# Graph attention on one core: mask by a comparison on VectorE, slope's product on ScalarE, minimum on VectorE, the row's extreme as one more column

## What was changed

The mask is made by VectorE (`is_le` against 0) in `scores`, no longer by ScalarE. `z` gets one more column, in which the row's minimum is put by the sum; the slope's product is one ScalarE activation for each half of the columns (scale 0.2, bias `s1 * (0.2 - 1)`) into `bow`, and it treats that column too. The minimum of `bow` and `z` is a plain two-operand operation on VectorE, and one scalar step makes the exponential's bias from the extra column. GpSimd does nothing in this stage any more. Each `acc` takes a PSUM allocation of 512 columns, of which 256 are used. The semaphores are renamed to fit, and the reciprocal waits for the exponential of its tile.

```diff
@@ -349 @@
...
@@ -364,21 +362,21 @@
     inv_done = core.sem("ga_inv_done")
     added = core.sem("ga_added")
     G = len(GROUPS)
-    HALVES = slice(0, NP // 2), slice(NP // 2, N)
+    HALVES = slice(0, NP // 2), slice(NP // 2, N + 1)
     first = [sum(GROUPS[:g]) for g in range(G)]
     with Stage(core) as st:
         adj = [st.sb(f"ga_adj{s}", [P, NP]) for s in range(2)]
-        z = [st.sb(f"ga_z{s}", [P, N]) for s in range(2)]
+
+        z = [st.sb(f"ga_z{s}", [P, NP]) for s in range(2)]
+        bow = st.sb("ga_bow", [P, NP])
         E = [st.sb(f"ga_E{s}", [P, NP]) for s in range(2)]
-        leak = st.sb("ga_leak", [P, N])
-        slope, one = st.sb("ga_slope", [P, 1]), st.sb("ga_one", [P, 1])
         Phi = [st.sb(f"ga_Phi{g}", [P, max(GROUPS), P], F32R) for g in range(2)]
         Plo = [st.sb(f"ga_Plo{g}", [P, max(GROUPS), P], F32R) for g in range(2)]
-        MX, MS, ML, NM, SUM, INV = range(6)
-        top = st.sb("ga_top", [P, 6, 2])
-        s1s = st.sb("ga_s1s", [P, T])
+        NM, SUM, INV = range(3)
+        top = st.sb("ga_top", [P, 3, 2])
+        s1 = st.sb("ga_s1", [P, 2])
         turn = [st.ps(f"ga_turn{g}", [P, 8, P]) for g in range(2)]
-        acc = [st.ps(f"ga_acc{s}", [P, D]) for s in range(2)]
+        acc = [st.ps(f"ga_acc{s}", [P, 512])[:, 0:D] for s in range(2)]
         block = st.block()
 
         @block.sync
@@ -387,46 +385,32 @@
                 for s in range(2):
                     t = i * 2 + s
                     sp.wait_ge(summed, t + 1)
-                    sp.wait_ge(masked, t + 1)
+                    sp.wait_ge(masked, t * 2 + 1)
                     sp.dma_start(adj[s][:, :], A["adj"][bass.ds(t * P, P), :]).then_inc(adj_loaded[s], 16)
-
-        @block.gpsimd
-        def _(pool):
-            pool.memset(slope[:, :], SLOPE).then_inc(const_set, 1)
-            pool.memset(one[:, :], 1.0).then_inc(const_set, 1)
-            pool.wait_ge(const_set, 2)
-            pool.sem_inc(scored, 2)
-            with pool.Fori(0, T // 2) as i:
-                for s in range(2):
-                    t = i * 2 + s
-                    pool.wait_ge(m_step, t * 3 + 4)
-                    for half, cols in enumerate(HALVES):
-                        pool.wait_ge(scored, t * 2 + (half + 1))
-                        pool.tensor_tensor(leak[:, cols], z[s][:, cols], slope[:, :].broadcast_to([P, cols.stop - cols.start]),
-                                           ALU.mult).then_inc(leaked, 1)
 
         @block.vector
         def _(dve):
             def scores(t, s):
 
-                at = bass.ds(t, 1)
-                dve.wait_ge(masked, t + 3)
-                dve.sem_inc(wait_held, 1)
-                dve.tensor_tensor_reduce(out=z[s][:, :], in0=z[s][:, :], in1=s2row[:, 0:N], scale=1.0,
+                dve.wait_ge(adj_loaded[s], (t - s) * 8 + 16)
+                dve.wait_ge(expd, t + 1)
+                dve.tensor_scalar(z[s][:, 0:N], adj[s][:, 0:N], 0.0, None, ALU.is_le).then_inc(masked, 1)
+                dve.wait_ge(masked, t * 2 + 5)
+                dve.tensor_scalar(s1[:, s:s + 1], s1b[:, bass.ds(t, 1)], SLOPE - 1, None, ALU.mult).then_inc(masked, 1)
+                dve.tensor_tensor_reduce(out=z[s][:, 0:N], in0=z[s][:, 0:N], in1=s2row[:, 0:N], scale=1.0,
                                          scalar=3e38, op0=ALU.add, op1=ALU.min,
-                                         accum_out=top[:, MX, s:s + 1]).then_inc(topped, 1)
-                dve.wait_ge(topped, t + 1)
-                dve.tensor_tensor(top[:, MS, s:s + 1], top[:, MX, s:s + 1], s1b[:, at], ALU.add).then_inc(m_step, 1)
-                dve.wait_ge(m_step, t * 3 + 2)
-                dve.scalar_tensor_tensor(top[:, ML, s:s + 1], top[:, MS, s:s + 1], SLOPE, top[:, MS, s:s + 1], ALU.mult, ALU.min).then_inc(m_step, 1)
-                dve.wait_ge(m_step, t * 3 + 3)
-                dve.tensor_scalar(top[:, NM, s:s + 1], top[:, ML, s:s + 1], s1b[:, at], UNIT, ALU.subtract, ALU.mult).then_inc(m_step, 1)
-
-            def relu(t, s, half):
+                                         accum_out=z[s][:, N:N + 1]).then_inc(scored, 1)
+
+            def top_of(t, s):
+
+                dve.wait_ge(bent, t * 2 + 4)
+                dve.tensor_scalar(top[:, NM, s:s + 1], z[s][:, N:N + 1], UNIT, None, ALU.mult).then_inc(top_done, 1)
+
+            def bend(t, s, half):
 
                 cols = HALVES[half]
                 dve.wait_ge(leaked, t * 2 + (half + 1))
-                dve.scalar_tensor_tensor(z[s][:, cols], leak[:, cols], s1s[:, bass.ds(t, 1)], z[s][:, cols], ALU.add, ALU.min).then_inc(scored, 1)
+                dve.tensor_tensor(z[s][:, cols], bow[:, cols], z[s][:, cols], ALU.min).then_inc(bent, 1)
 
             def add(t, s):
 
@@ -443,20 +427,24 @@
                     dve.tensor_tensor(Plo[g % 2][:, 0:n, :], turn[g % 2][:, 0:n, :], Phi[g % 2][:, 0:n, :].bitcast(F32),
                                       ALU.subtract).then_inc(lo_done, 1)
                     if g < 2 and ahead >= 1:
-                        relu(t + 1, 1 - s, g)
+                        bend(t + 1, 1 - s, g)
+                    if g == 1 and ahead >= 1:
+                        top_of(t + 1, 1 - s)
                     if g == 1 and not (isinstance(t, int) and t == 0):
                         add(t - 1, 1 - s)
                     if g == 2 and ahead >= 2:
                         scores(t + 2, s)
+                dve.wait_ge(expd, t + 3)
                 dve.reciprocal(top[:, INV, s:s + 1], top[:, SUM, s:s + 1]).then_inc(inv_done, 1)
 
 
             for s in range(2):
                 dve.memset(E[s][:, N:NP], 0.0)
-            dve.tensor_scalar(s1s[:, :], s1b[:, :], SLOPE - 1, None, ALU.mult).then_inc(m_step, 1)
             scores(0, 0)
-            relu(0, 0, 0)
-            relu(0, 0, 1)
+            dve.sem_inc(bent, 2)
+            bend(0, 0, 0)
+            bend(0, 0, 1)
+            top_of(0, 0)
             scores(1, 1)
             for s in range(2):
                 tile(s, s, 2)
@@ -470,22 +458,23 @@
 
         @block.scalar
         def _(act):
-            def mask(t, s):
-                act.wait_ge(adj_loaded[s], (t - s) * 8 + 16)
-                act.wait_ge(expd, t + 1)
-
-                act.activation(z[s][:, :], adj[s][:, 0:N], ACT.Relu, scale=-(UNIT * UNIT), bias=one[:, :]).then_inc(masked, 1)
-
             def degrees(t, s):
 
                 act.wait_ge(adj_loaded[s], (t - s) * 8 + 16)
                 act.wait_ge(e_free, t + 1)
                 act.activation(E[s][:, 0:N], adj[s][:, 0:N], ACT.Copy, accum_out=degree[:, bass.ds(t, 1)]).then_inc(summed, 1)
 
+            def leak(t, s, half):
+
+                cols = HALVES[half]
+                act.wait_ge(scored, t + 1)
+                act.wait_ge(bent, t * 2 + (half + 1))
+                act.activation(bow[:, cols], z[s][:, cols], ACT.Identity, scale=SLOPE, bias=s1[:, s:s + 1]).then_inc(leaked, 1)
+
             def weights(t, s):
-                act.wait_ge(scored, t * 2 + 4)
+                act.wait_ge(top_done, t + 1)
                 act.wait_ge(summed, t + 3)
-                act.activation(E[s][:, 0:N], z[s][:, :], ACT.Exp, scale=-UNIT, bias=top[:, NM, s:s + 1],
+                act.activation(E[s][:, 0:N], z[s][:, 0:N], ACT.Exp, scale=-UNIT, bias=top[:, NM, s:s + 1],
                                accum_out=top[:, SUM, s:s + 1]).then_inc(expd, 1)
 
             def high(t, g):
@@ -496,9 +485,11 @@
 
             def tile(t, s, ahead):
                 high(t, 0)
-                if ahead >= 2:
-                    mask(t + 2, s)
+                if ahead >= 1:
+                    leak(t + 1, 1 - s, 0)
                 high(t, 1)
+                if ahead >= 1:
+                    leak(t + 1, 1 - s, 1)
                 high(t, 2)
                 if ahead >= 1:
                     weights(t + 1, 1 - s)
@@ -508,13 +499,12 @@
 
             act.sem_inc(summed, 2)
             act.sem_inc(expd, 2)
-            act.sem_inc(masked, 2)
-            act.wait_ge(const_set, 2)
-            mask(0, 0)
-            mask(1, 1)
+            act.sem_inc(masked, 4)
             degrees(0, 0)
+            leak(0, 0, 0)
+            leak(0, 0, 1)
+            degrees(1, 1)
             weights(0, 0)
-            degrees(1, 1)
             with act.Fori(0, T // 2 - 1) as i:
                 for s in range(2):
                     tile(i * 2 + s, s, 2)
```

More of the change, by code:

```diff
@@ L351, in gat_attend @@
     summed = core.sem("ga_summed")
[L352 to L355, removed]
+    scored = core.sem("ga_scored")
     leaked = core.sem("ga_leaked")
-    scored = core.sem("ga_scored")
+    bent = core.sem("ga_bent")
+    top_done = core.sem("ga_top_done")
     expd = core.sem("ga_expd")
```

## What the kernel has to compute

```python
s1 = Wh1 @ a_w
s2 = Wh2 @ a_w
e = s1[:, None] + s2[None, :] + a_b
e = jnp.where(e >= 0, e, ALPHA * e)          # ALPHA = 0.2
e = jnp.where(adj > 0, e, NEG_BIG)           # NEG_BIG = -9e15
att = jax.nn.softmax(e, axis=1)
return att @ (h @ fc_w + fc_b)
```

## Baseline

| what | us |
|---|---|
| time, median of 3 runs | 4800.22 (4800.06 to 4801.88) |
| span of the profiled execution | 4798.8 |
| one row tile in the middle of the attention (299.01 to 315.20 by the start of the first L429) | 16.18 |
| busy in the window 280 to 446 (166 us): PE, DVE, ACT, POOL | 135.07, 148.29, 126.34, 62.48 |
| L415, sum and row's minimum, 128x3327, mean | 3.61 |
| L477, mask on ScalarE, 128x3327, mean | 3.07 |
| L483, degrees, 128x3327, mean | 2.97 |
| first L443 of the stage, start | 120.53 |
| last L436 of the stage, start | 537.69 |

### Its profile

The page is one execution under the profiler, slowest core; times in us unless marked ns, Lnnn a source line. Parts: engine busy times, 40 slices in busy tenths (PEclk is TensorE's granted clock), DMA queues, the critical chain, the costliest instruction groups (busy, mean ns, idle before and its releaser), DMA issues. The chain is left out here.

```text
span 4798.8 us, 91217 instructions
## 1 busy us (share of the span) xinstructions
PE 3935.3 (82%) x28184; PEld 3250.4 (68%) x28184; DVE 2834.7 (59%) x5429; ACT 1719.7 (36%) x2801; POOL 1439.8 (30%) x1696
## 2 busy tenths in 40 slices
PE   4888557479989899898998989999669996896281
PEld 3777432357767677676776777777469995895271
DVE  4898645367767577675776767754443335444164
ACT  3777423003333333333333333344343332331151
POOL 0333100004434344343443433455123332000415
PEclk8999879559999999999999999999789998997596
DMA  2322037410010200101001010000031111452364
GB/s 80 114 99 107 36 108 254 95 43 0 0 44 0 44 0 0 44 0 44 0 0 44 0 43 1 0 1 0 2 100 52 57 53 53 160 182 100 121 204 123
DMA packets 160757, 289.11 MB, mean 60 GB/s; under 512 B 45813, under 2 KB 141767, under 8 KB 150868
## 3 DMA queue, kind: packets, MB, share of 16 engines
q1 hardware_dynamic: 149776, 257.00, 17.5%
q0 software_dynamic: 10864, 30.67, 2.0%
HBM read 214.91 MB, written 72.97 MB: 60 GB/s over the span
## 5 line engine op out<-in xcount | busy, mean ns | idle before, releaser
L1038 ACT ACTIVATE at_P<-at_S 128x512 f32<-128x512 f32 x1352 | 807.9, 598 | 1469.5 <-PE at_S L1072 1375.4
L944 DVE TENSOR_REDUCE at_part<-at_T 128x512 f32 (+1 forms) x1352 | 918.0, 686 | 573.2 <-PE at_T L1058 572.4
L932 POOL TENSOR_TENSOR at_even<-at_even,at_P 128x256 f32<-128x256 f32 x1144 | 887.2, 776 | 1105.8 <-ACT at_P L1038 1098.0
L1072 PE MATMUL at_S<-at_Qhi,at_Khi 98*128 (+1 forms) x2704 | 850.7, 315 | 35.3 <-ACT at_P L1038 18.9
L959 DVE TENSOR_TENSOR at_odd<-at_odd,at_P 128x256 f32<-128x256 f32 x1144 | 656.7, 574 | 208.4 <-ACT at_P L1038 207.0
L1072 PE MATMUL at_S<-at_Qhi,at_Klo 98*128 (+1 forms) x2704 | 766.9, 284 | 0.0
L1072 PE MATMUL at_S<-at_Qlo,at_Khi 98*128 (+1 forms) x2704 | 765.9, 283 | 0.0
L1081 PE MATMUL at_U<-at_P,at_V 128*64 128x256 f32 x5408 | 744.4, 395 | 0.0
L1058 PE MATMUL at_T<-at_Khi,at_Qhi 98*128 (+1 forms) x2704 | 606.4, 316 | 136.4 <-DMA at_Qlo<-qr 111.7
L1072 PEld LDWEIGHTS at_S<-at_Qhi,at_Khi 98*128 98x128 f32 x2704 | 515.9, 191 | 240.1 <-issue 190.9
L1058 PEld LDWEIGHTS at_T<-at_Khi,at_Qhi 98*128 98x128 f32 x2704 | 451.2, 207 | 213.8 <-issue 105.4
(11 more groups left out here) (299 smaller groups left out, 7074.5 us busy)
## 6 DMA issues: line engine op xcount, KB each, us to landing
ga_adj<-in_adj_dram SPq DMA_DIRECT2D x26, 1664.0 KB, 6.8
ca_adj<-in_adjT_dram SPq DMA_DIRECT2D x26, 1664.0 KB
ed_rows<-combine SPq DMA_DIRECT2D x52, 512.0 KB, 3.6
es_w<-in_L_ffn_W_dram SPq DMA_DIRECT2D x64, 256.0 KB
qc<-lu_hilo SPq DMA_DIRECT2D x32, 416.0 KB, 3.1
kc<-lu_hilo SPq DMA_DIRECT2D x32, 416.0 KB, 3.2
slots_in<-rt_zero POOLq DMA_DIRECT2D x11, 768.0 KB, 14.0
es_x<-slots_in SPq DMA_DIRECT2D x32, 264.0 KB
```

Source lines behind the costliest of these rows:

```text
L932: pool.tensor_tensor(even[:, :], even[:, :], half, ALU.add).then_inc(even_sum, 1)
L944: dve.tensor_reduce(part[:, at, 2 * j:2 * j + 2].rearrange("p a t -> p (a t)"), Tp[slot2(j)][:, :, :], AX.X, ALU.max).then_inc(top_part, 1)
L1038: act.activation(Pr[slotp(j)][:, :, :], Sp[slot2(j)][:, :, :], ACT.Exp, scale=SCALE).then_inc(expd, 1)
L1072: done = pe.matmul(Sp[slot2(j)][:, half, :], x[b][:, k], y[b][:, cols], start=(n == 0), stop=(n == 2))
```

## Timing with the edit

New time over old: 0.9981, so close to no change.

The changed kernel takes 4790.41 us (median of 16 runs, 4786.19 to 4799.40); the kernel before takes 4800.44 us over as many (4797.74 to 4806.51). The ratio is 0.9981, with a 95% interval of 0.9973 to 0.9988: 10 us faster where 25 were forecast. The profiled execution has a span of 4784.6 us, 14.2 us under the span before.

A forecast was written before the change was run, and what follows sets the result against it. No engine was full; a ScalarE-VectorE loop set the graph attention's 16.18 us tile, then a TensorE loop of 15.4 us. Saving 20 us over 25 tiles plus 6 in the first gave 4800 - 26 = 4774; predicted 4775 us, range 4762 to 4795.

The forecast's parts named there:

- the change of every other stage: Stages outside the graph attention: no term given; the sum was 4800 - 26 = 4774 us.
- the transposes and products in the tile's loop: TensorE's term in the graph attention tile's new loop: 2.9 us, from the two high parts' distance in the last tile.
- What bounds the graph attention: Graph attention tile: the old ScalarE-VectorE loop falls to about 14.4 us and another, through TensorE, binds at 15.4 us.
- the two slow minimums: VectorE in a graph attention tile: first and second minimum together cost 3.8 us instead of 6.5.
- The mask at twice the minimum's rate: VectorE's comparison with a constant in each graph attention tile: 1.95 us for 3327 columns, half the minimum's 67 ns step.
- The strongest rival: Mask comparison at the minimum's rate, 3.6 us: new loop 17.1 us, kernel 4819 us; slower in all had 0.11.
- The slowdown by GpSimd: Graph attention: the first minimum takes 4.53 us beside GpSimd's multiplication; removing GpSimd's work removes the slowdown.
- The size of the loop: Graph attention's new loop: 15.4 us a tile with handovers, 0.8 us a tile less, 20 us over 25 tiles.
- the slope product: ScalarE's second slope product in the new tile loop: 1.6 us.
- The mask with its scalar step: VectorE in the new tile loop: mask 1.9 us and its scalar step 0.2 us.
- The first tile: Graph attention's first tile, with all three engines in a row: 6 us shorter.

## Looking back

### Why the prediction was wrong

The forecast was 4775 us within 4762 to 4795, and 4790.41 came. The direction held and the time lies inside the range, but the gain was 10 us where 25 were forecast. The main cause is a cost outside the part that was looked at: a later stage that the diff does not touch lost 9.8 us, because the change made ScalarE's program 7 instructions longer ahead of it; with ScalarE's program 7 shorter again that stage took 9.4 us less. The graph attention itself became 16.7 us shorter where 26 were forecast; 1 of the missing 9 lies in the first tile and 8 behind it, where 11.8 us came and not 20. Two steps of the prediction failed: it put the change of every other stage at nothing, without a reason, and it took the transposes and products in the tile's loop as 2.9 us where 3.28 were measured.

**What bounds the graph attention: held.** The prediction said that once the two slow minimums are gone, another loop through TensorE binds: second high part, second slope product, minimum, extreme and sum into X, low part, mask, minimum with sum, last low part, transposes and products. The trace shows these end to end between the starts of two high parts at 304.66 and 320.49 us. With the comparison over half the columns, 0.86 us less work, the tile fell by 0.88 us.

**The mask at twice the minimum's rate: held.** 1.95 us was forecast for 3327 columns; it took 1.88. The strongest rival, 3.6 us for the mask and 4819 us in all, did not come. The Trainium skill, VectorE: DVE Perf Modes, section "What auto-detection actually checks", says that VectorE takes a doubled mode (2x_2P) when a single source and the destination are in SBUF and their outermost dimensions are both even or equal, and that a tensor_tensor, as a two-source operation, reaches only the doubled mode that wants every tensor to be 16-bit (2x_1P). The trace agrees: 1.88 us for 3327 columns against 1.89 us for a two-operand minimum of 1664.

**The slowdown by GpSimd: held.** The prediction laid the slow first minimum to GpSimd's multiplication beside it. That minimum fell from 4.53 to 1.89 us; its form changed too, but the undisturbed one of the old form took 1.94. With GpSimd's product put back beside the changed kernel, the plain minimums took 4.39 us, or 2.69 and 2.86, and the tile rose from 15.8 to 17.4 us. The minimums of 4.39 and 2.86 us there, and the one of 4.53 us in the kernel before, all ended 1.74 or 1.75 us after GpSimd's product, so the two engines took turns. The Trainium skill, GPSIMD Engine Reference, section "1. Specifications", lists the SBUF interfaces as shared with VectorE, with contention where a VectorE instruction has two SBUF inputs; the trace agrees, 1.89 against 4.39 us for one such instruction.

**The size of the loop: missed by 0.4 us a tile.** 15.4 us was forecast, 15.8 came, so the tile saved 0.4 us and not 0.8. The terms of the forecast add up to 15.35 us, which left almost nothing for handovers. 0.38 us lies in one term: the transposes and products of the last group were taken as 2.9 us, the distance between two high parts in the last tile, where TensorE ran on without a pause. In the loop TensorE stands idle until the last low part ends at 317.21 us, and the high part that needs its products starts at 320.49: 3.28 us. In a running stream the last product adds only the 0.12 us by which products follow each other (319.99 to 320.10); here its own 0.28 us and 0.11 us until the high part starts count whole, and 0.06 us pass before the first transpose. The kernel before had a group that started from an idle TensorE, in its last tile, and it took 3.13 us to the next high part. The rest is the slope product: 1.71 us from its start to the minimum's (305.48 to 307.19) where 1.6 was forecast. The mask with its scalar step took 2.1 us (310.61 to 312.71), as forecast. The gain was also counted for 25 tiles, but the last two distances between sums into X gained nothing: 11.31 and 9.03 us before, 11.40 and 9.09 after.

**The first tile: 5 us instead of 6.** From the stage's start to the first low part it went from 31.4 to 26.5 us. ScalarE loads its table at 106.80 for 1.28 us, after the exponential's bias is there (106.01 to 106.16), and the exponential starts at 108.09; before, the load lay in a wait.

**What was not seen at all: 10 us lost in a later attention.** The prediction summed the graph attention alone and took the rest as fixed. The 8-head attention, untouched by the diff, went from 2340.4 to 2350.2 us. It is a loop over pairs of heads, and at both jumps back to the loop's start ScalarE waits for nothing that a semaphore explains, while 5 MB are loaded for the heads to come. Before, the wait was in two pieces of 8.6 and 6.4 us with a table load and two exponentials between them; after, it was 17.4 us in one piece. The change made ScalarE's program 7 instructions longer ahead of that loop. Taking 7 instructions away again from the changed kernel, with the other engines' programs left alone, gave waits of 8.3 and 6.4 us, a head loop of 2340.8 us and a time of 4784.67 us, 0.9956 of the kernel before on the same chip. Adding 7 idle copies to the kernel before, and nothing else, gave 17.2 us, 2350.1 us and 4815.55 us against 4805.98. So the length of ScalarE's program ahead of the loop, which sets the place of the loop's code, is the cause, shown from both sides. Why 7 places matter is in part open. A DMA queue that the trace calls "instruction" moved, at the first jump, 2 packets in the first wait and 1 in the second with the shorter program, and 3 in the single wait with the longer one; each wait had a packet in its last 2.6 us. This fits a code fetch in pieces, where the table load and the two exponentials are in an earlier piece before and in the last one after. That this queue feeds ScalarE, and which instructions each packet holds, is not shown. The Trainium skill, Runtime: NRT & Kernel Launch, section "Instruction fetch mechanics", says that a taken jump to code outside the two blocks that an engine holds forces a fetch by DMA before it goes on. The trace agrees with a wait at each of the two jumps, 8.6 or 17.4 us long.

**The sum.** 16.7 us gained in the graph attention less 9.8 lost in the 8-head attention is 7 us; the medians differ by 10. In the profiled pair, whose spans differ by 14.2 us, 1.6 us of the gain lie ahead of the graph attention and 4.5 us in the sparse experts (172.1 to 167.6 us). The sparse experts took 169.5 us in the changed kernel with the shorter ScalarE program and 173.6 us in the kernel before with the longer one; what moves them stays open. The wider PSUM allocation of `acc` was not tried alone.

### What to carry to other kernels

When a diff changes the number of instructions on an engine ahead of a later loop, look at the "issue" waits at that loop's jumps back in both traces before crediting or blaming the edited stage: here seven instructions were worth 10 us, more than half of what the edit gained. Whether the loads that run during these waits make them longer was not tried. Take a loop's TensorE term from a group that starts with TensorE idle (3.13 us in the trace before, 3.28 after), not from the distance between two groups in a running stream (2.9 us). And count GpSimd's time against VectorE's where the two overlap: the same minimum took 1.9 us beside an idle GpSimd and up to 4.4 beside a multiplying one.

### What the runs showed of the hardware

- Seven instructions more or less on ScalarE ahead of the head loop decided whether it waited 8.6 and 6.4 us in two pieces or 17.4 us in one at the same jump. Six kernels fell into two groups: head loops of 2340.4 and 2340.8 us with the shorter ScalarE program, and of 2349.8, 2349.8, 2350.1 and 2350.2 us with the one 7 instructions longer.
- VectorE's two-operand minimum and GpSimd's multiplication did not run side by side: the plain minimum took up to 4.39 us instead of 1.89 in the tiles looked at, the three-operand one of the kernel before 4.53 instead of 1.94, and both ended 1.75 us after GpSimd's product, and in the tile where both minimums fell beside GpSimd its pair of products took 7.53 us instead of 5.88 to 6.00.
- VectorE's comparison of 3327 fp32 columns took 1.88 us and of 1664 columns 1.02 us, while its sum with a minimum, two operands, took 3.62 us for 3327.
